# The LayerNorm scaling of a transformer tower moves from VectorE to ScalarE

## The chip, the cores and the metric

The kernel runs on one core of a Trainium2 chip. Its time is the device time of one execution in microseconds (us), from three timed runs. A core has TensorE (PE, matrix products and transposes into PSUM), VectorE (DVE), ScalarE (ACT), GpSimd (POOL) and SyncE (SP, which here only issues DMAs). Each works through its own instructions strictly in order and waits on semaphores for the others.

## The reference, cut to what matters

Eight batches of 512 tokens go through one tower of width 256:

```python
h = W[x] + 2.0 * lora_B @ lora_A[:, x]           # token embedding with a low-rank part
h = h + attention(layernorm(h))                  # 16 heads of 64, linear attention with cos/sin features
n = layernorm(h)
h = h + n @ W_ffn.T + b + n @ lilora.T

def layernorm(x, eps=1e-5):                      # no gain, no bias
    m, v = mean(x), var(x)
    return (x - m) / sqrt(v + eps)
```

All of it is in fp32. A product of two fp32 matrices is made of three products of halves: a rounded part `hi` and a remainder `lo` of each operand, hi*hi + lo*hi + hi*lo.

## The kernel before, in words

A batch is four tiles of 128 tokens; two tiles are a pair. The token rows are gathered by GpSimd's indirect DMAs two batches ahead. The program is software-pipelined by hand: during the attention of batch b (the loop over `c`, its four tiles), the same engines also prepare the first LayerNorm and the q, k, v projection of batch b+1 ("nxt"), and finish the second LayerNorm and the feed-forward of batch b-1 ("prev"). Batches 0 and 7 are written out, 1 to 6 run in a loop of two. There is no scheduler: the order on each engine is the order in which the functions are called.

A LayerNorm of one pair takes this path. VectorE makes statistics (`norm_stats`, L841: mean and variance in `ln_mv`). GpSimd adds epsilon and raises to the power -0.5 (`norm_rstd`, L315 to L324: `ln_ve`, `ln_rstd`). VectorE applies both to two tiles of 128x256 (`norm_apply`, L853 to L860) and raises the semaphore `s_y`. TensorE waits for it and transposes the pair (`turn_y`, L406, matmuls of L413). ScalarE copies out the rounded part (`y_hi`, L713), VectorE the remainder (`y_lo`, L862), and the projection (`qkv`, L417) or feed-forward (`ffn`, L525) follows.

The four transposes in a steady batch stand at fixed places of TensorE's stream (`between`, L569). The text names them so:

- place A, tile 0: pair 0 of `y1` of the next batch (L572). It stands right after `state(b, 0)` and `cross(b, 0, 1)`.
- place B, tile 1: pair 1 of `y1` of the next batch (L583).
- place C, tile 2: pair 0 of `y2` of the batch before (L575).
- place D, tile 3: pair 1 of `y2` of the batch before (L577).

Places A and B occur in batches 0 to 6 (seven times), C and D in batches 1 to 7 (seven times). The first batch's own `y1` and the last batch's own `y2` are turned outside the loop, at the start and at the tail.

Per tile c of the attention, ScalarE copies two halves of the heads out of PSUM (`heads_hi`, L722) and rounds the state (`state_hi`, L718), which waits for VectorE's masked state (`mask_state`, L932), which waits for TensorE's `state` (L503). VectorE masks four groups of attention weights (`mask`, L923) and makes the remainder of the heads (`heads_lo`, L944), which waits for `heads_hi`. `v_copy` (L662) empties the two PSUM banks of the projection. GpSimd also adds the bias of the feed-forward (`add_bias`, L303), straight behind the last `norm_rstd` of a batch.

Of the kernel before, what the change touches and what calls it, by code (L numbers as in the profile page):

```python
# [21 lines left out]
ALU = mybir.AluOpType  # L22
ACT = mybir.ActivationFunctionType

P = 128
# [30 lines left out]
N_CONST = C_TILE + C  # L56
# [49 lines left out]
def tower(nc, idx, table, wqkv, wo, wff, ld_t, lu_t, da, ua_t, lb_t, bias, consts, out):  # L106
    with ExitStack() as ctx:
# [30 lines left out]
        ln_rstd = [sb(f"ln_rstd{i}", [P, C]) for i in (1, 2)]  # L138
        V = sb("V", [P, C, HE])
# [57 lines left out]
        s_rstd = [sem(f"ln{i}_rstd") for i in (1, 2)]  # L197
        s_y = [sem(f"y{i}_ready") for i in (1, 2)]
# [89 lines left out]
        def _(pool):  # L288
# [26 lines left out]
            def norm_rstd(which, b, pair):  # L315
# [3 lines left out]
                cols = [cst[:, i:i + 1].to_broadcast([P, c.stop - c.start]) for i in (C_EPS, C_POWER)]  # L319
# [4 lines left out]
                                        ALU.pow).then_inc(s_rstd[which], 1)  # L324

# [332 lines left out]
        def _(act):  # L658
# [31 lines left out]

            def k_groups(b):
# [51 lines left out]
            copy(wqkv_hi[:, 1, :], raw_qkv[:, 1, :]).then_inc(s_whi, 1)  # L743
            y_hi(0, y1_hi, b0, 0)
            act.wait_ge(s_wdone, 1)
# [5 lines left out]
            def run(b, first, last):  # L751
# [25 lines left out]
                for c in range(C):  # L777
# [7 lines left out]
                    if c == 0:  # L785
                        left(6)
                    heads_hi(b, c, 0)
# [6 lines left out]
                    if c == 0:  # L794
                        if not last:
                            y_hi(0, y1_hi, nxt, 0)
                        left(7)
# [5 lines left out]
                    heads_hi(b, c, 1)  # L803
                    ahead(3)
# [6 lines left out]
            for part in range(3):  # L811
                y_hi(1, y2_hi, Batch(BATCHES - 1), part)
# [3 lines left out]
        def _(dve):  # L816
# [35 lines left out]

            def norm_apply(which, x, y, b, pair):  # L853
                dve.wait_ge(s_rstd[which], done(b, 2, pair + 1))

                part = tiles(b, pair, which == 1)
                for c in range(part.start, part.stop):
                    last = nc.vector.tensor_scalar(y[:, c, :], x[:, c, :], ln_mv[which][:, c, 0:1],  # L858
                                                   ln_rstd[which][:, c:c + 1], ALU.subtract, ALU.mult)
                last.then_inc(s_y[which], 1)  # L860
# [119 lines left out]
            norm_apply(0, h1[:, 0, :, :], y1, b0, 0)  # L980
# [3 lines left out]
            norm_apply(0, h1[:, 0, :, :], y1, b0, 1)  # L984
# [5 lines left out]
            def run(b, first, last):  # L990
# [8 lines left out]

                def apply(which, pair):  # L1000
                    if which == 0 and not last:
                        norm_apply(0, x1, y1, nxt, pair)
# [24 lines left out]
                for c in range(C):  # L1027
                    mask(b, c, 2)
                    mask(b, c, 3)
                    if c < 2:  # L1030
                        apply(0, c)
# [115 lines left out]
```

## Time and profile before

| | before |
|---|---|
| median of 3 runs | 412.8 us (412.7 to 413.07) |
| profiled execution, span | 411.1 us |
| around the span (412.8 - 411.1) | 1.7 us |
| PE busy | 384.1 us, 93% |
| DVE busy | 309.6 us, 75% |
| ACT busy | 181.0 us, 44% |
| POOL busy | 89.5 us, 22% |

The span is from the first to the last instruction of one execution taken with the profiler; the timed runs have no profiler and include a little before and after. The profile shows no time of its own for that execution beside the span. Busy times overlap between engines. The share that an engine is busy doesn't say what the time hangs on; for that one reads who waited for whom, and then the instructions in order of time around such a wait.

### The profile page before, as it was taken

What the parts mean: (1) busy time and instruction counts of PE and PEld (TensorE: products, weight loads), DVE (VectorE), ACT (ScalarE), POOL (GpSimd) and SP (SyncE); (2) the same over time, 40 slices, a digit from 0 to 9 for tenths busy, and PEclk for the clock granted to TensorE, in tenths of its full rate; (3) what the DMA queues carried; (4) which work ended last, traced back from release to release, by engine and by line L of the source; (5) the groups of instructions that cost most, each with busy time, mean ns of one, the idle gap of its engine ahead of it and who ended that gap; (6) DMA issues with size and microseconds to landing.
All of it is one profiled execution on the core that took longest, in us unless ns stands there. A gap on an engine that the chain in (4) does not pass through costs nothing.

```text
span 411.1 us, 8832 instructions
## 1 busy us (share of the span) xinstructions
PE 384.1 (93%) x3280; PEld 335.4 (82%) x3280; DVE 309.6 (75%) x639; ACT 181.0 (44%) x386; POOL 89.5 (22%) x137
## 2 busy tenths in 40 slices
PE   3288999999999999999999999999999999999995
PEld 1177788988799888988799788998789887998794
DVE  3648876789847996689939897489957898358993
ACT  2137565624535343544445345453446345352220
POOL 5810130005300341005300143004400013000331
PEclk9999999999999999999999999999999999999997
DMA  6600010001010010101010010100010000100002
GB/s 196 202 3 3 0 54 2 0 2 55 2 53 0 17 41 0 51 0 53 0 51 0 0 53 0 51 0 26 26 41 10 0 0 0 53 2 2 1 7 96
DMA packets 8260, 11.82 MB, mean 29 GB/s; under 512 B 1050, under 2 KB 6960, under 8 KB 8240
## 3 DMA queue, kind: packets, MB, share of 16 engines
q1 hardware_dynamic: 6288, 5.94, 4.3%
q0 software_dynamic: 1536, 4.33, 3.6%
q10 hardware_dynamic: 416, 1.28, 1.0%
q8 instruction: 13, 0.21, 0.2%
q14 instruction: 7, 0.06, 0.0%
HBM read 7.36 MB, written 4.19 MB: 28 GB/s over the span
## 4 chain that ended last, share of the span: by engine, by line
PE 89%; DVE 4%; POOL 3%; issue 1%; ACT 1%; DMA 1%; DVEq 0%; SPq 0%
PE ps L366 83%; PE ps L413 4%; DVE y L858 3%; POOL emb L298 2%; PE ps L392 2%; DMA idx_sb<-in_idx 1%; ACT k_group L660 1%; POOL k_group L330 0%; POOL q_group L330 0%; DVE y_lo L866 0%; DVE wqkv_lo L972 0%; ACT y_hi L660 0%; POOL ln_rstd L323 0%; DVE ln L845 0%; PE ps L397 0%
## 5 line engine op out<-in xcount | busy, mean ns | idle before, releaser
L929 DVE TENSOR_TENSOR wts<-ps,cst 128x512 f32<-128x512 f32 x128 | 82.0, 682 | 5.2 <-PE ps L366 5.1
L366 PE MATMUL ps<-wo_hi,at_hi 128*128 128x256 f32 x256 | 73.7, 288 | 0.0
L660 ACT ACTIVATE at_hi<-ps 128x512 fp32r<-128x512 f32 x64 | 38.2, 597 | 79.9 <-PE ps L366 79.2
L320 POOL TENSOR_TENSOR ln_ve<-ln_mv,cst 128x2 f32<-128x2 f32 (+1 forms) x33 | 7.3, 222 | 299.8 <-DVE ln_mv L850 299.8
L366 PE MATMUL ps<-wo_lo,at_hi 128*128 128x256 f32 x256 | 72.2, 282 | 0.0
L366 PE MATMUL ps<-wo_hi,at_lo 128*128 128x256 f32 x256 | 72.1, 282 | 0.0
L660 ACT ACTIVATE V<-ps 128x352 f32<-128x352 f32 (+1 forms) x96 | 43.2, 452 | 63.9 <-PE ps L366 63.8
L366 PE MATMUL ps<-wts,V 128*64 128x128 f32 x1024 | 70.0, 279 | 0.0
L366 PE MATMUL ps<-wqkv_hi,y_hi 128*128 128x352 f32 x192 | 67.2, 350 | 1.7 <-DVE y_lo L866 1.7
L366 PEld LDWEIGHTS ps<-wts,V 128*64 128x64 f32 x1024 | 54.6, 137 | 16.0 <-issue 13.4
L366 PE MATMUL ps<-wqkv_lo,y_hi 128*128 128x352 f32 x192 | 62.5, 326 | 0.0
L366 PE MATMUL ps<-wqkv_hi,y_lo 128*128 128x352 f32 x192 | 62.5, 326 | 0.0
L366 PEld LDWEIGHTS ps<-wo_hi,at_hi 128*128 128x128 f32 x256 | 48.3, 189 | 1.2 <-issue 0.3
L366 PEld LDWEIGHTS ps<-wo_hi,at_lo 128*128 128x128 f32 x256 | 48.3, 189 | 0.9
L366 PEld LDWEIGHTS ps<-wo_lo,at_hi 128*128 128x128 f32 x256 | 48.2, 188 | 0.0
L947 DVE TENSOR_TENSOR at_lo<-ps,at_hi 128x512 fp32r<-128x512 f32 x64 | 43.8, 684 | 5.0 <-ACT at_hi L660 5.0
L366 PEld LDWEIGHTS ps<-wqkv_hi,y_hi 128*128 128x128 f32 x192 | 36.8, 191 | 6.7 <-issue 3.8
L366 PE MATMUL ps<-q_head,k_group 128*128 128x512 f32 x128 | 41.2, 402 | 0.8 <-ACT k_group L660 0.8
L858 DVE TENSOR_SCALAR y<-h,ln_mv,ln_rstd 128x256 f32<-128x256 f32 x64 | 36.6, 612 | 2.3 <-POOL ln_rstd L323 2.3
L366 PEld LDWEIGHTS ps<-wqkv_hi,y_lo 128*128 128x128 f32 x192 | 36.9, 192 | 0.4
L366 PEld LDWEIGHTS ps<-wqkv_lo,y_hi 128*128 128x128 f32 x192 | 36.6, 191 | 0.0
L298 POOL DMA_INDIRECT emb<-in_table,idx_cur x32 | 32.0, 999 | 8.7 <-issue 8.7
(83 smaller groups left out, 594.5 us busy)
## 6 DMA issues: line engine op xcount, KB each, us to landing
out_h<-outb SPq DMA_DIRECT2D x7, 512.0 KB, 2.8
V<-in_wqkv ACTq DMA_DIRECT2D x1, 1056.0 KB, 5.0
outb<-in_wo SPq DMA_DIRECT2D x1, 1024.0 KB, 7.8
emb<-in_table,idx_cur POOLq DMA_INDIRECT x32, 2.8
raw_ff<-in_wff SPq DMA_DIRECT2D x1, 256.0 KB, 2.7
out_h<-outb SPq DMA_DIRECT2D x1, 256.0 KB, 2.1
out_h<-outb SPq DMA_DIRECT2D x2, 128.0 KB, 1.7
cst<-in_consts ACTq DMA_DIRECT2D x1, 198.5 KB, 2.7
```

The lines of the kernel that those rows point to most:

```text
L298: pool.indirect_dma_start(out=emb[:, b.parity, c, :], out_offset=None, in_=table, in_offset=bass.IndirectOffsetOnAxis(ap=idx_cur[:, b.pari ...
L320: nc.gpsimd.tensor_tensor(ln_ve[which][:, c], ln_mv[which][:, c, 1], cols[0], ALU.add).then_inc(s_ve[which], 1)
L366: return nc.tensor.matmul(*args, skip_group_check=True, **kw)
L392: last = nc.tensor.transpose(dst[:, c * P:(c + 1) * P], src(c), ident)
L413: last = nc.tensor.transpose(turned(which, b)[:, j * P:(j + 1) * P], y[:, c.start + i, k * P:(k + 1) * P], ident)
L660: return nc.scalar.activation(dst, src, ACT.Copy)
L858: last = nc.vector.tensor_scalar(y[:, c, :], x[:, c, :], ln_mv[which][:, c, 0:1], ln_rstd[which][:, c:c + 1], ALU.subtract, ALU.mult)
L929: tt(wts[:, c % 2, g * HG:(g + 1) * HG, :], ps[:, 5 + n % 2, :].rearrange("p (h t) -> p h t", t=P), causal.unsqueeze(1).to_broadcast([P, H ...
L947: tt(at_lo[:, i, c, :], heads_ps[:, i, :], at_hi[:, i, c, :].bitcast(F32), ALU.subtract)\
```

## The change

The two instructions of `norm_apply` go from VectorE to ScalarE. An activation computes func(scale * x + bias), here with the function Identity, scale = `ln_rstd` and bias = -mean * `ln_rstd`, both columns with one value for each partition. GpSimd makes the bias with two more small instructions for each pair: `ln_neg` = -mean ahead of the old two, and `ln_shift` = `ln_neg` * `ln_rstd` behind them, which waits for `ln_rstd` by semaphore. ScalarE waits for `ln_shift`. A few guards against overwriting are added. Work per LayerNorm is otherwise the same, and TensorE's stream isn't changed.

```diff
@@ norm_rstd, GpSimd
                 pool.wait_ge(s_mv[which], done(b, 2, pair + 1))
                 c = tiles(b, pair, which == 1)
-                cols = [cst[:, i:i + 1].to_broadcast([P, c.stop - c.start]) for i in (C_EPS, C_POWER)]
+                cols = [cst[:, i:i + 1].to_broadcast([P, c.stop - c.start]) for i in (C_EPS, C_POWER, C_MINUS)]
+                if which == 0 and (b.reg is not None or b.fixed > 0):
+                    pool.wait_ge(s_y[which], done(b + -1, 2, 2))
+                if which == 1 and (b.reg is not None or b.fixed > 0):
+                    pool.wait_ge(s_y[which], done(b + -1, 2, 2))
+                nc.gpsimd.tensor_tensor(ln_neg[which][:, c], ln_mv[which][:, c, 0], cols[2], ALU.mult)
                 nc.gpsimd.tensor_tensor(ln_ve[which][:, c], ln_mv[which][:, c, 1], cols[0],
                                         ALU.add).then_inc(s_ve[which], 1)
                 pool.wait_ge(s_ve[which], done(b, 2, pair + 1))
                 nc.gpsimd.tensor_tensor(ln_rstd[which][:, c], ln_ve[which][:, c], cols[1],
                                         ALU.pow).then_inc(s_rstd[which], 1)
+                pool.wait_ge(s_rstd[which], done(b, 2, pair + 1))
+                nc.gpsimd.tensor_tensor(ln_shift[which][:, c], ln_neg[which][:, c], ln_rstd[which][:, c],
+                                        ALU.mult).then_inc(s_shift[which], 1)
@@ ScalarE, new
+            def norm_apply(which, b, pair):
+                act.wait_ge(s_shift[which], done(b, 2, pair + 1))
+                act.wait_ge(s_lbs, 1)
+                if which == 0 and (b.reg is not None or b.fixed > 0):
+                    act.wait_ge(s_ytp[0], done(b + -1, 2, 2))
+                x, y = ((h1[:, b.parity, :, :], y1), (h2, y2))[which]
+                part = tiles(b, pair, which == 1)
+                for c in range(part.start, part.stop):
+                    last = nc.scalar.activation(y[:, c, :], x[:, c, :], ACT.Identity,
+                                                scale=ln_rstd[which][:, c:c + 1],
+                                                bias=ln_shift[which][:, c:c + 1])
+                last.then_inc(s_y[which], 1)
@@ ScalarE, start
+            norm_apply(0, b0, 0)
             y_hi(0, y1_hi, b0, 0)
+            norm_apply(0, b0, 1)
             act.wait_ge(s_wdone, 1)
@@ ScalarE, the loop over the tiles c of batch b
+                    if c == 1 and not last:
+                        norm_apply(0, nxt, 1)
+                    if c == 2 and not first:
+                        norm_apply(1, prev, 0)
                     heads_hi(b, c, 0)
                     if c < C - 1:
                         state_hi(b, c)
...
                     if c == 0:
                         if not last:
+                            norm_apply(0, nxt, 0)
                             y_hi(0, y1_hi, nxt, 0)
                         left(7)
...
                     heads_hi(b, c, 1)
+                    if c == 2 and not first:
+                        norm_apply(1, prev, 1)
                     ahead(3)
@@ ScalarE, tail
             for part in range(3):
+                norm_apply(1, Batch(BATCHES - 1), part)
                 y_hi(1, y2_hi, Batch(BATCHES - 1), part)
@@ VectorE: norm_apply and its calls are gone; in the loop over c
                     mask(b, c, 2)
                     mask(b, c, 3)
-                    if c < 2:
-                        apply(0, c)
-                    if c == 2:
-                        apply(1, 0)
                     if c < C - 1:
                         mask_state(b, c)
...
-                    if c == 2:
-                        apply(1, 1)
-                        if first:
+                    if c == 2 and first:
```

In the rows below, a line number is that of the kernel that they come from: L660 before is L672 after (the copy of ScalarE), L858 before is the apply of VectorE, L711 after is that of ScalarE, L929 before is L955 after (a mask).

ScalarE, loop batch, tile 0, before: from the first half of the heads (`at_hi`) on.

```order
L723 ISA
L660 ACTIVATE at_hi<-ps 128x4x128
L719 ISA
L660 ACTIVATE st_hi<-st_mask 128x256
L714 ISA
L660 ACTIVATE y1_hi<-ps 128x2x256
```

The same stretch after.

```order
L748 ISA
L672 ACTIVATE at_hi<-ps 128x4x128
L744 ISA
L672 ACTIVATE st_hi<-st_mask 128x256
L704 ISA
L707 REGISTER_ALU
L711 ACTIVATE y1<-h1,ln_shift1,ln_rstd1 128x256 x2
L672 ACTIVATE y1_hi<-ps 128x2x256
```

The two applies of place A now stand behind the rounding of the state (`st_hi`), where VectorE had them ahead of its own masking of the state.

ScalarE, loop batch, tile 2, before: from the end of tile 1 on.

```order
L660 ACTIVATE V<-ps 128x352
L723 REGISTER_ALU
L660 ACTIVATE at_hi<-ps 128x4x128
L719 REGISTER_ALU
L660 ACTIVATE st_hi<-st_mask 128x256
...
L660 ACTIVATE y2_hi<-ps 128x2x256
L723 REGISTER_ALU
L660 ACTIVATE at_hi<-ps 128x4x128
L663 REGISTER_ALU
L660 ACTIVATE V<-ps 128x352
```

The same stretch after.

```order
L672 ACTIVATE V<-ps 128x352
L704 REGISTER_ALU
L711 ACTIVATE y2<-h2,ln_shift2,ln_rstd2 128x256 x2
L748 REGISTER_ALU
L672 ACTIVATE at_hi<-ps 128x4x128
L744 REGISTER_ALU
L672 ACTIVATE st_hi<-st_mask 128x256
...
L672 ACTIVATE y2_hi<-ps 128x2x256
L748 REGISTER_ALU
L672 ACTIVATE at_hi<-ps 128x4x128
L704 REGISTER_ALU
L711 ACTIVATE y2<-h2,ln_shift2,ln_rstd2 128x256 x2
```

The applies of place C stand ahead of the tile's first copy of heads, and those of place D behind its second.

VectorE, loop batch, end of tile 2 and start of tile 3, before.

```order
L845 BN_STATS ln<-h 128x6 x2
L850 BN_AGGR ln_mv<-ln 128x2 x2
L866 TENSOR_TENSOR y_lo<-ps,y_hi 128x2x256
L945 REGISTER_ALU
L947 TENSOR_TENSOR at_lo<-ps,at_hi 128x4x128
L858 TENSOR_SCALAR y<-h,ln_mv,ln_rstd 128x256 x2
L926 REGISTER_ALU
L929 TENSOR_TENSOR wts<-ps,cst 128x512
```

The same stretch after.

```order
L880 BN_STATS ln<-h 128x6 x2
L885 BN_AGGR ln_mv<-ln 128x2 x2
L892 TENSOR_TENSOR y_lo<-ps,y_hi 128x2x256
L971 REGISTER_ALU
L973 TENSOR_TENSOR at_lo<-ps,at_hi 128x4x128
L952 REGISTER_ALU
L955 TENSOR_TENSOR wts<-ps,cst 128x512
```

The applies of place D are gone between the remainder of the heads (`at_lo`) and the masks of tile 3.

## Rows read from the trace of the kernel before

**Rows 1.** The profile's first part: busy us (share of the span), count of instructions.

```profile
PE 384.1 (93%) x3280; PEld 335.4 (82%) x3280; DVE 309.6 (75%) x639; ACT 181.0 (44%) x386; POOL 89.5 (22%) x137
```

**Rows 2.** Waits of PE: line, releaser, us in total, times, longest.

```profile
PE ps L413 <- DVE y L858: 8.6, 8, 3.8
```

**Rows 3.** Timeline of a loop batch, place A: start us, us, engine, line, operation [idle before].

```profile
178.94 0.73 DVE L858 TENSOR_SCALAR y<-h,ln_mv,ln_rstd 128x256 f32<-128x256 f32 x2
...
180.31 0.64 PE L366 MATMUL ps<-V,k_rep 128*32 128x256 f32 x8
...
180.88 0.66 PE L413 MATMUL ps<-cst,y 128*128 128x128 f32 x4
181.01 0.42 DVE L935 TENSOR_TENSOR st_mask<-ps,cst 128x256 f32<-128x256 f32 x1 [1.35 <-PE ps L366]
...
181.47 0.42 ACT L660 ACTIVATE st_hi<-st_mask 128x256 fp32r<-128x256 f32 x1 [0.45 <-DVE st_mask L935]
181.79 0.58 ACT L660 ACTIVATE y_hi<-ps 128x512 fp32r<-128x512 f32 x1
```

**Rows 4.** Timeline of batch 0, place A.

```profile
43.88 0.66 PE L413 MATMUL ps<-cst,y 128*128 128x128 f32 x4
44.02 0.42 DVE L935 TENSOR_TENSOR st_mask<-ps,cst 128x256 f32<-128x256 f32 x1 [0.73 <-PE ps L366]
```

**Rows 5.** Groups by line and shape: busy us, mean ns of one, idle before.

```profile
L858 DVE TENSOR_SCALAR y<-h,ln_mv,ln_rstd 128x256 f32<-128x256 f32 x64 | 36.6, 612 | 2.3 <-POOL ln_rstd L323 2.3
L660 ACT ACTIVATE st_hi<-st_mask 128x256 fp32r<-128x256 f32 x24 | 10.1, 419 | 19.9 <-DVE st_mask L935 19.9
...
L679 ACT ACTIVATE fk<-th,cst 128x64 f32<-128x64 f32 x8 | 2.8, 356 | 0.2
...
L681 ACT ACTIVATE fk<-th 128x64 f32<-128x64 f32 x8 | 2.0, 246 | 0.0
```

**Rows 6.** Timeline of a loop batch, from GpSimd's work for place C to place D.

```profile
194.66 0.19 POOL L320 TENSOR_TENSOR ln_ve<-ln_mv,cst 128x2 f32<-128x2 f32 x1 [1.11 <-DVE ln_mv L850]
194.92 0.72 POOL L323 TENSOR_TENSOR ln_rstd<-ln_ve,cst 128x2 f32<-128x2 f32 x1
...
195.12 0.60 ACT L660 ACTIVATE at_hi<-ps 128x512 fp32r<-128x512 f32 x1 [1.27 <-PE ps L366]
...
196.71 0.68 DVE L947 TENSOR_TENSOR at_lo<-ps,at_hi 128x512 fp32r<-128x512 f32 x1
...
197.33 0.60 PE L413 MATMUL ps<-cst,y 128*128 128x128 f32 x4
...
197.75 1.28 DVE L929 TENSOR_TENSOR wts<-ps,cst 128x512 f32<-128x512 f32 x2
...
198.95 0.74 DVE L845 BATCH_NORM_STATS2 ln<-h 128x6 f32<-128x256 f32 x2
...
200.12 0.19 POOL L320 TENSOR_TENSOR ln_ve<-ln_mv,cst 128x2 f32<-128x2 f32 x1 [4.48 <-DVE ln_mv L850]
...
201.05 2.56 POOL L311 TENSOR_TENSOR outb<-h,bias_sb 128x512 f32<-128x512 f32 x2
...
201.20 2.56 DVE L858 TENSOR_SCALAR y<-h,ln_mv,ln_rstd 128x256 f32<-128x256 f32 x2
202.74 0.50 PE L366 MATMUL ps<-q_group,st 128*128 128x256 f32 x2
...
203.91 0.63 PE L413 MATMUL ps<-cst,y 128*128 128x128 f32 x4 [0.67 <-DVE y L858]
```

**Rows 7.** Timeline of the start and of the tail, the ends of two chains.

```profile
20.78 1.09 PE L413 MATMUL ps<-cst,y 128*128 128x128 f32 x4 [3.82 <-DVE y L858]
...
23.54 0.63 PE L366 MATMUL ps<-wqkv_hi,y_hi 128*128 128x352 f32 x1 [1.67 <-DVE y_lo L866]
...
405.44 0.44 PE L413 MATMUL ps<-cst,y 128*128 128x128 f32 x2
```

**Rows 8.** Windows at the tail: stretch, length, busy us of each engine, granted clock, DMA share, GB/s.

```profile
404.60:405.50 0.90, 0.88 (x7) 0.82 (x7) 0.79 (x2) 0.00 (x0) 0.14 (x1) 1.00 0.00 0
406.80:408.50 1.70, 1.65 (x6) 1.35 (x6) 0.29 (x1) 0.00 (x0) 0.00 (x0) 0.50 0.22 77
```

More of the change, by code:

```diff
@@ L55 @@
 C_EPS, C_POWER, C_TILE = C_HALFPI + 1, C_HALFPI + 2, C_HALFPI + 3
-N_CONST = C_TILE + C
+C_MINUS = C_TILE + C
+N_CONST = C_MINUS + 1
 STEPS = [0, 4, 9, 12, 16, 20, 24, 28, 32]
@@ L138, in tower @@
         ln_rstd = [sb(f"ln_rstd{i}", [P, C]) for i in (1, 2)]
+        ln_neg = [sb(f"ln_neg{i}", [P, C]) for i in (1, 2)]
+        ln_shift = [sb(f"ln_shift{i}", [P, C]) for i in (1, 2)]
         V = sb("V", [P, C, HE])
@@ L197, in tower @@
         s_rstd = [sem(f"ln{i}_rstd") for i in (1, 2)]
+        s_shift = [sem(f"ln{i}_shift") for i in (1, 2)]
         s_y = [sem(f"y{i}_ready") for i in (1, 2)]
@@ L851, in norm_stats @@
                 last.then_inc(s_mv[which], 1)
[L853 to L860, printed above, removed]
             def y_lo(which, hi, lo, b, pair):
@@ L979, in _ @@
             add_lora(b0, 1)
-            norm_apply(0, h1[:, 0, :, :], y1, b0, 0)
             norm_stats(0, h1[:, 0, :, :], (s_h1, 2), b0, 1)
@@ L983, in _ @@
             y_lo(0, y1_hi, y1_lo, b0, 0)
-            norm_apply(0, h1[:, 0, :, :], y1, b0, 1)
             dve.wait_ge(s_ff, 16)
@@ L998, in stats @@
                         norm_stats(1, h2, (s_h2, done(prev, 2, pair + 1)), prev, pair)
-                def apply(which, pair):
-                    if which == 0 and not last:
-                        norm_apply(0, x1, y1, nxt, pair)
-                    if which == 1 and not first:
-                        norm_apply(1, h2, y2, prev, pair)
                 def lo(which, pair):
@@ L1074, in run @@
                         if last:
-                            norm_apply(1, h2, y2, b, 0)
                             add_attention(b, 1)
@@ L1082, in _ @@
             y_lo(1, y2_hi, y2_lo, e, 0)
-            norm_apply(1, h2, y2, e, 1)
             add_attention(e, 2)
@@ L1087, in _ @@
             add_ffn(e, 0)
-            norm_apply(1, h2, y2, e, 2)
             y_lo(1, y2_hi, y2_lo, e, 2)
@@ L1112, in constants @@
     a[:, C_POWER] = -0.5
+    a[:, C_MINUS] = -1.0
     return a
```

## The prediction

> **What bounds the kernel now.** I read the busy shares first, then who waited for whom on TensorE, then the timeline around each of its waits. TensorE is busy 93% of the span, VectorE 75%, ScalarE 44%, GpSimd 22% [rows 1]. So freeing VectorE brings nothing by itself; only what makes TensorE wait less, or more, counts. Of the operation that moves, the waits of TensorE show one line: its transposes waited for VectorE's apply 8.6 us in eight times [rows 2]. The longest, 3.8 us, is at the start [rows 7]; the other seven make 8.6 - 3.8 = 4.8 us, 0.69 us each. These are place D, once in each of batches 1 to 7; one of them shows 0.67 us [rows 6]. There two applies took 2.56 us while GpSimd's `add_bias` ran beside them from 201.05 to 203.61 [rows 6]; at place A two take 0.73 us [rows 3]. The mean of 612 ns over 64 [rows 5] mixes both.
>
> At place A TensorE doesn't wait: the applies were issued on VectorE at 178.94 and done at 179.67, and the transposes start at 180.88, right behind `state` [rows 3]. That is 1.21 us of slack, and it comes from VectorE doing the apply before it waits for `state`.
>
> **What one pair of applies costs on ScalarE.** The trace has no activation with two columns. The nearest is `st_hi`, the same 128x256, with immediates only: 0.42 us, and the next activation starts 0.32 us after it, so neighbours overlap by 0.10 [rows 3, 5]. A bias column shows in the Sin activations of 64 elements: 356 ns with it, 246 without, so 0.11 us [rows 5]. Two columns: 0.42 + 0.22 = 0.64 at most; I take 0.60 (the first of a pair may carry some of the 0.11 for other reasons), and 0.60 + 0.50 = 1.10 us for a pair. From below: the columns are free, 0.42 + 0.32 = 0.74 us. From above: two instructions of 0.82 us (a 128x512 copy takes 0.60 [rows 6], plus 0.22), 0.82 + 0.72 = 1.54 us. I stay near the `st_hi` row, as the shape is the same.
>
> The Trainium skill, "ScalarE: Activation LUTs", What ACT_TABLE_LOAD costs, says that each column operand adds about 93 ns to 186 ns + 0.833 ns per element. Its estimate for 256 elements and two columns is 0.586 us, 1.08 us a pair; the sum below would be 0.1 us lower. The trace's 0.11 for one column is close to it.
>
> **Place A, batches 0 to 6.** On ScalarE the applies now stand behind `st_hi`. That waits for VectorE's `st_mask`, and that for TensorE's `state`, which is the work directly ahead of the transposes. So TensorE, done with `state`, waits for a round trip: `st_mask` from 181.01, `st_hi` from 181.47, first apply from 181.79, pair done at 181.79 + 1.10 = 182.89, and TensorE starts 0.15 us after a release (applies end 203.76, transposes 203.91 [rows 6]): 183.04 instead of 180.88, so 2.16 us. Nothing on TensorE can go ahead of the transposes. The columns themselves were ready long before; this wait is one of order, not of data. Batch 0 has the same shape: transposes at 43.88, `st_mask` at 44.02 [rows 4], against 180.88 and 181.01. Seven times 2.15 = **15.1 us**. Bounds: pair 0.74 gives 1.80 each, 12.6; pair 1.54 gives 2.60, 18.2.
>
> **Place B, batches 0 to 6.** The applies wait for GpSimd's four small instructions, ahead of tile 1's first heads copy. I add `ln_neg` and `ln_shift` at 0.2 us each (an addition of the same shape takes 0.19, the power 0.72 [rows 6]; bounds 0.1 and 0.72 each). The heads copy then comes some 2 us late, the masks of tile 2 about 0.9 us late, but I find TensorE more than 1 us behind each of these. Cost 0; if that cover is thinner than I read it, 0.1 to 0.3 us a batch.
>
> **Places C and D.** The gain should come here, since the 2.56 us are gone from VectorE. But C's applies stand ahead of the heads copy. GpSimd starts at 194.66 [rows 6]; neg 0.19, eps 0.26, power 0.78, shift 0.20 bring 196.09; the pair 196.14 to 197.24; the transposes can start at 197.39 against 197.33: 0.06 us. The heads copy starts at 197.14 instead of 195.12. On VectorE `at_lo` starts 0.63 us behind it (197.77, before 196.71), and the masks 1.04 us behind that (197.75 - 196.71 [rows 6]), so 198.81, before 197.75. Everything queued behind the waiting `at_lo` slips with it: the statistics for D start at 198.95 + 1.06 = 200.01, GpSimd starts at 200.12 + 1.06 = 201.18, ends 1.43 later at 202.61; the pair 202.66 to 203.76; transposes at 203.91. Before: 203.91. So two delays eat the whole gain: D still waits about 0.6 us, and the term for batches 1 to 6 is **0**. Bounds: short pairs save 0.36 us twice, which gives back the 0.67 in full, -4.0 in six batches; GpSimd's two at 0.72 would add 1 us at C and again on the way to D, but that is far from the 0.19 row; I take +0.5 a batch as the upper end, +3.0.
>
> Batch 7 has no projection of a next batch; output projections stand between, and the slack is larger. I take 0.5 of its 0.7 us as gained: **-0.5**.
>
> **Start and tail.** At the start the first transposes, at 20.78 [rows 7], come later by neg and shift, 0.4 us, and by 1.10 - 0.73 = 0.37 us: 0.8. The first projection, at 23.54, was held by a weight remainder and `y_lo` on VectorE, which now are done earlier for want of applies; some 0.3 is won back. **+0.5** (0 to +1.0). At the tail the last transposes at 405.44 [rows 7] stand behind feed-forward matmuls that keep TensorE busy 0.88 of 0.90 us [rows 8]: **0** (to +0.5).
>
> **Sum.** 15.1 + 0 + 0 - 0.5 + 0.5 + 0 = 15.1 us. The profiled execution spans 411.1 us, so 426.2; the median of the timed runs lies 1.7 us above it, so 427.9, and I say 428.
>
> **Rivals.**
>
> 1. *The clock falls in the new wait.* At the tail TensorE had two waits of about 1 us near each other and then ran at a granted clock of 0.50, against 1.00 before [rows 8], that is 1.2 instead of 2.4 GHz. The new wait is 2.15 us in one piece, in every batch. For it: it is longer than each of those. Against: they were two in a row with little work between, while work is dense on both sides of place A, and the 0.67 us at D leave no mark. The price from rows: 7 times the work that fits into some 4 us at half speed, about 1.9 us lost each time (my estimate from the first matmuls behind 23.54 [rows 7], of 352 columns, which start 0.29 us apart, where later ones start 0.16 apart). If all seven waits do it: 428 + 13 = 441. If three do: 434.
>
> 2. *The activations are cheap.* Pair 0.74 us: place A 12.6, D gives back 4.0 + 0.7 in batch 7, start 0.2: 411.1 + 12.6 - 4.7 + 0.2 = 419.2, plus 1.7 = 421. Against it stands the 0.11 us of one column.
>
> 3. *Not slower: the collision at D is the whole story.* If TensorE got `y1` at place A before 180.88, only D would change, 7 times -0.69 = -4.8, and the time were 408. It decides at one point: ScalarE's pair at place A would have to end before 180.7, but it stands behind `st_hi`, whose input is made from the matmuls that end there. Only if `state` were not really the last work ahead of the transposes could this be. The Trainium skill, "GPSIMD Engine Reference", Specifications, has GpSimd share its SBUF interfaces with VectorE, in contention with VectorE instructions in a two-port mode or with two SBUF inputs; the 2.56 against 0.73 us agree. By that rule alone the change is a gain of the size of this case.
>
> 4. *The slip of C reaches further.* The remainder of tile 2's second heads half comes at about 202.3 and the state product that needs it starts at 202.74 [rows 6]. If each step of the chain is 0.1 us longer, D waits 1.2 us instead of 0.6 and B adds 0.2: +5 us, 433.
>
> **How the numbers follow.** The forecast's case (425 to 431) 0.60, the clock 0.18, cheap activations 0.09, the longer slip 0.08, not slower 0.05. The likeliest is 428. The range goes down to 423, which leaves out the third case and half of the second, and up to 434, which holds the longer slip and the clock case with three drops. What a measurement of this kernel can tell from no change is about 0.2%, 0.8 us. All cases but the third are slower: 0.95; within 0.2% 0.01, faster 0.04.
>
> **What would show it.** In the waits of TensorE, transposes waiting for ScalarE's apply: seven near 2.1 us at tile 0 and seven of at most 0.8 at tile 3; an apply of about 0.6 us; in a loop batch `st_hi` ending right where the first apply of `y1` starts; the statistics for D a good 1 us later against their batch; VectorE busy some 37 us less with no gain from it; GpSimd's `ln_neg` and `ln_shift` near 0.2 us. It would be wrong if no wait stood at tile 0, if the granted clock fell behind it, or if the wait at tile 3 were gone.

## The result and the profile after

The changed kernel takes 434.6 us (median of 4 runs, 433.2 to 437.0), the kernel before 412.9 us (412.7 to 413.1) beside it: a ratio of 1.053, 95% interval 1.050 to 1.056. I had predicted 428, 423 to 434. The direction and the place were right, the size was too small by 6.6 us. The runs of the changed kernel spread over 3.8 us, those of before over 0.4. The mean granted clock of TensorE goes with it: 0.975, 0.979, 0.984 and 0.984 of full speed in the runs of 437.0, 435.2, 434.0 and 433.2 us. The profiled execution is the slowest of the four (437.0 us, span 435.2), and the books below are made against it.

The busy shares in the changed kernel:

```profile
PE 394.1 (91%) x3280; PEld 343.9 (79%) x3280; DVE 277.9 (64%) x575; ACT 211.6 (49%) x450; POOL 99.8 (23%) x203
```

Its waits of TensorE (line waited for, releaser, us in total, times, longest):

```profile
PE ps L425 <- ACT y L711: 22.9, 14, 5.7
```

VectorE is freed of 31.7 us against [rows 1], and the kernel is slower all the same. The wait of the transposes has grown from 8.6 to 22.9 us [rows 2]: 5.7 at the start, seven of 2.07 at place A, and the remaining 2.7 us in six at place D. And TensorE is busy 10 us longer with the same 3280 matmuls: each must have taken longer somewhere.

Place A in batch 3, the timeline (start us, us, engine, line, operation [idle before]), which answers to [rows 3]:

```profile
191.81 0.64 PE L378 MATMUL ps<-V,k_rep 128*32 128x256 f32 x8
...
192.52 0.42 DVE L961 TENSOR_TENSOR st_mask<-ps,cst 128x256 f32<-128x256 f32 x1 [1.99 <-PE ps L378]
...
192.98 0.42 ACT L672 ACTIVATE st_hi<-st_mask 128x256 fp32r<-128x256 f32 x1 [0.45 <-DVE st_mask L961]
193.30 1.07 ACT L711 ACTIVATE y<-h,ln_shift,ln_rstd 128x256 f32<-128x256 f32 x2
...
194.52 0.69 PE L425 MATMUL ps<-cst,y 128*128 128x128 f32 x4 [2.07 <-ACT y L711]
...
195.86 0.41 PE L378 MATMUL ps<-wo_hi,at_hi 128*128 128x256 f32 x1
...
196.08 0.41 PE L378 MATMUL ps<-wo_hi,at_lo 128*128 128x256 f32 x1
196.29 0.41 PE L378 MATMUL ps<-wo_lo,at_hi 128*128 128x256 f32 x1
```

The chain is the predicted one, link by link: state, `st_mask`, `st_hi`, the pair in 1.07 us, transposes. From state to transposes it takes 2.71 us where it took 0.57 [rows 3], so 2.14 more. What comes behind it isn't in the prediction's sum: matmuls of 256 columns start 0.21 us apart, and each takes 0.41, where such a one takes 0.28 and starts 0.12 apart elsewhere. Windows of 4 us behind the transposes of place A in the seven batches (stretch, length, busy us of each engine, granted clock, DMA share, GB/s):

```profile
48.40:52.40 4.00, 4.00 (x34) 3.54 (x35) 2.19 (x4) 1.66 (x3) 0.00 (x0) 1.00 0.00 0
92.60:96.60 4.00, 3.89 (x18) 3.63 (x18) 2.00 (x4) 0.60 (x1) 0.00 (x0) 0.58 0.00 0
143.40:147.40 4.00, 3.85 (x18) 3.69 (x18) 2.04 (x4) 0.60 (x2) 0.00 (x0) 0.57 0.02 4
194.40:198.40 4.00, 3.88 (x18) 3.65 (x18) 2.01 (x4) 0.60 (x1) 0.00 (x0) 0.57 0.00 0
245.20:249.20 4.00, 3.81 (x20) 3.48 (x21) 2.09 (x4) 0.65 (x2) 0.00 (x0) 0.62 0.00 0
296.10:300.10 4.00, 3.79 (x22) 3.52 (x24) 2.28 (x5) 0.66 (x2) 0.00 (x0) 0.66 0.00 0
347.00:351.00 4.00, 3.85 (x24) 3.57 (x26) 2.57 (x5) 0.61 (x2) 0.00 (x0) 0.69 0.00 0
```

In batches 1 to 6 the granted clock is 0.57 to 0.69, so most of the stretch ran at 1.2 instead of 2.4 GHz; in batch 0 it stayed at 1.00 behind the same wait. This is the first rival. The Trainium skill, "TensorE: Matmul & The Clock Gate", HAM oscillation — how this bites in real kernels, describes a kernel in which waits for DMAs between bursts of matmuls throttle the clock again each time; those waits are longer than this one. Here 2.07 us were enough in six of seven batches, and in batch 0 they weren't.

The start, which answers to [rows 7]:

```profile
18.76 1.29 POOL L328 TENSOR_TENSOR ln_neg<-ln_mv,cst 128x2 f32<-128x2 f32 x1
18.78 1.23 DVE L998 TENSOR_TENSOR wqkv_lo<-V,wqkv_hi 128x1056 fp32r<-128x1056 f32 x1
20.02 0.18 POOL L329 TENSOR_TENSOR ln_ve<-ln_mv,cst 128x2 f32<-128x2 f32 x1
...
22.56 1.09 PE L425 MATMUL ps<-cst,y 128*128 128x128 f32 x4 [5.69 <-ACT y L711]
...
25.16 0.63 PE L378 MATMUL ps<-wqkv_hi,y_hi 128*128 128x352 f32 x1 [1.50 <-DVE y_lo L892]
```

VectorE's remainder of the weights moved forward into the place of the applies, and now runs beside GpSimd's first small instruction: `ln_neg` takes 1.29 us instead of about 0.2. In the kernel before the same collision stood behind the first pair's rstd, where only the second pair felt it:

```profile
21.57 1.23 DVE L972 TENSOR_TENSOR wqkv_lo<-V,wqkv_hi 128x1056 fp32r<-128x1056 f32 x1
21.73 1.11 POOL L320 TENSOR_TENSOR ln_ve<-ln_mv,cst 128x2 f32<-128x2 f32 x1 [1.86 <-DVE ln_mv L850]
```

The Trainium skill, "GPSIMD Engine Reference", Specifications, has GpSimd contend with VectorE instructions that have two SBUF inputs; `wqkv_lo` is one, and both rows agree.

Place D in batch 3:

```profile
216.23 0.19 POOL L328 TENSOR_TENSOR ln_neg<-ln_mv,cst 128x2 f32<-128x2 f32 x1 [5.01 <-DVE ln_mv L885]
...
217.65 1.09 ACT L711 ACTIVATE y<-h,ln_shift,ln_rstd 128x256 f32<-128x256 f32 x2 [1.91 <-POOL ln_shift L335]
...
218.88 0.63 PE L425 MATMUL ps<-cst,y 128*128 128x128 f32 x4 [0.48 <-ACT y L711]
```

The wait is 0.48 us, before 0.67 [rows 6].

The books, from the start times of the same transposes in both profiled executions:

| stretch | before | after | more | of it |
|---|---|---|---|---|
| to place A of batch 0 | 43.88 | 48.36 | 4.48 | start 2.35, A 2.13 |
| on to place A of batch 1 | 42.22 | 44.35 | 2.13 | A 2.13 |
| on to place A of batch 6 | 236.89 | 254.44 | 17.55 | 5 x (A 2.13 + clock 1.59 - D 0.21) |
| on to the last transposes | 82.45 | 83.10 | 0.65 | clock about 1.5, D and batch 7 about -0.85 |
| on to the end | 5.66 | 4.95 | -0.71 | last matmuls at the full clock |
| span | 411.1 | 435.2 | 24.1 | |

The start's 2.35 us is read from TensorE's first product of `q_head` and `k_group`, at 41.37 against 39.02. The 1.59 us of the clock are what is left of the 3.51 us that each of these five batches takes longer; the last fall, counted up to place D of batch 6, makes 1.5. Two kernels below check the 1.59: where the wait is filled and the clock stays, a batch takes 49.3 us instead of 50.9, so 1.6; against the one with the wait of 1.58 us it is 1.5. The clock's share is 5 x 1.59 + 1.5, about 9.4 us. Without it the span would be 425.8 and the time 427.6.

### The profile page after: what moved, and what is told of

The parts are those of the page before. It is cut to its first block, busy times and chain, and to the rows that moved or that the text cites. A ratio compares the mean times of both kernels' runs of the same rounds, so it can differ in the third digit from the quotient of the medians.

```text
span 435.2 us, 8958 instructions
## 1 busy us (share of the span) xinstructions
PE 394.1 (91%) x3280; PEld 343.9 (79%) x3280; DVE 277.9 (64%) x575; ACT 211.6 (49%) x450; POOL 99.8 (23%) x203
## 3 DMA queue, kind: packets, MB, share of 16 engines
q10 hardware_dynamic: 416, 1.29, 1.0%
## 4 chain that ended last, share of the span: by engine, by line
PE 73%; DVE 7%; POOL 7%; ACT 6%; issue 5%; DMA 1%; ACTq 0%; DVEq 0%; POOLq 0%; SPq 0%
PE ps L378 67%; PE ps L425 4%; ACT y L711 4%; POOL ln_rstd L332 2%; POOL emb L302 2%; DVE ln L880 2%; DVE wts L955 2%; PE ps L404 2%; ACT at_hi L672 2%; DVE at_lo L973 1%; POOL ln_neg L328 1%; DVE ln_mv L885 1%; DVE st_mask L961 1%; POOL ln_shift L335 1%; DMA idx_sb<-in_idx 1%
## 5 line engine op out<-in xcount | busy, mean ns | idle before, releaser
L955 DVE TENSOR_TENSOR wts<-ps,cst 128x512 f32<-128x512 f32 x128 | 81.9, 682 | 5.4 <-PE ps L378 5.2
L328 POOL TENSOR_TENSOR ln_neg<-ln_mv,cst 128x2 f32<-128x2 f32 (+1 forms) x33 | 7.5, 227 | 311.7 <-DVE ln_mv L885 311.7
L378 PE MATMUL ps<-wo_hi,at_hi 128*128 128x256 f32 x256 | 76.3, 298 | 0.0
L378 PE MATMUL ps<-wo_lo,at_hi 128*128 128x256 f32 x256 | 74.9, 293 | 0.0
L378 PE MATMUL ps<-wo_hi,at_lo 128*128 128x256 f32 x256 | 74.8, 292 | 0.0
L672 ACT ACTIVATE V<-ps 128x352 f32<-128x352 f32 (+1 forms) x96 | 43.0, 450 | 52.0 <-PE ps L378 51.9
L672 ACT ACTIVATE at_hi<-ps 128x512 fp32r<-128x512 f32 x64 | 37.8, 591 | 59.3 <-PE ps L378 59.1
L711 ACT ACTIVATE y<-h,ln_shift,ln_rstd 128x256 f32<-128x256 f32 x64 | 35.0, 592 | 54.8 <-POOL ln_shift L335 54.7
L378 PEld LDWEIGHTS ps<-wo_hi,at_hi 128*128 128x128 f32 x256 | 51.5, 201 | 1.4 <-issue 0.3
L378 PEld LDWEIGHTS ps<-wo_hi,at_lo 128*128 128x128 f32 x256 | 51.5, 201 | 1.2
L378 PEld LDWEIGHTS ps<-wo_lo,at_hi 128*128 128x128 f32 x256 | 51.5, 201 | 0.0
L425 PE MATMUL ps<-cst,y 128*128 128x128 f32 x128 | 21.6, 294 | 22.9 <-ACT y L711 22.9
L425 PEld LDWEIGHTS ps<-cst,y 128*128 128x128 f32 x128 | 15.3, 149 | 29.5 <-issue 29.1
```

Source lines behind the costliest of these rows:

```text
L328: nc.gpsimd.tensor_tensor(ln_neg[which][:, c], ln_mv[which][:, c, 0], cols[2], ALU.mult)
L378: return nc.tensor.matmul(*args, skip_group_check=True, **kw)
L425: last = nc.tensor.transpose(turned(which, b)[:, j * P:(j + 1) * P], y[:, c.start + i, k * P:(k + 1) * P], ident)
L672: return nc.scalar.activation(dst, src, ACT.Copy)
L711: last = nc.scalar.activation(y[:, c, :], x[:, c, :], ACT.Identity, scale=ln_rstd[which][:, c:c + 1], bias=ln_shift[which][:, c:c + 1])
L955: tt(wts[:, c % 2, g * HG:(g + 1) * HG, :], ps[:, 5 + n % 2, :].rearrange("p (h t) -> p h t", t=P), causal.unsqueeze(1).to_broadcast([P, H ...
```

## Experiments

Every time is a median. Each ratio is to the kernel before on the same chip: 412.7 us for place A earlier, the first filling, place A alone, and B and C behind the heads; 412.8 for the second filling, the shorter wait, all orders mended and the first edit of the start; 412.2 for the other four. "Period" is the time from one batch's transposes at place A to the next one's: 47.4 us in the kernel before, 50.9 in the changed one.

**Place A, on ScalarE but earlier.** One call moved:

```diff
                     if c == 0:
                         left(6)
+                    if c == 0 and not last:
+                        norm_apply(0, nxt, 0)
                     if c == 1 and not last:
...
                         if not last:
-                            norm_apply(0, nxt, 0)
                             y_hi(0, y1_hi, nxt, 0)
```

> The changed kernel with one call moved: ScalarE's applies of place A stand ahead of tile 0's first heads copy instead of behind the rounding of the state. My theory (the order at place A costs seven waits of 2.07 us, and the clock that falls behind six of them about 1.6 us each) expects no wait at tile 0, a granted clock near 0.995, and 434.6 - 14.9 - 8 to 9.6, that is 410 to 413 us. The rival, that the time after the wait is lost for another cause that goes with the applies on ScalarE or the extra work of GpSimd, expects the low clock to stay and about 420 us.

Measured: 413.9 us, ratio 1.003 (1.002 to 1.004), clock 1.000. Its waits:

```profile
PE ps L425 <- ACT y L711: 9.0, 8, 5.7
```

In batches 1 to 6 no wait is left at A; batch 0 keeps 0.55 us of its 2.07. The rest of these 9.0 us is the start and D. With the waits 20.7 of the 21.7 us are gone, the clock's share too. ScalarE as such costs next to nothing; the place in its stream does. The time is 0.9 us above what I had expected. I had taken 8 to 9.6 us for the clock off the median, but that is the share of the slowest run; the median's is about 7 (an estimate: 434.6 - 427.6). And the wait left in batch 0 adds 0.55.

**The same order on VectorE.** The kernel before, with one call moved:

```diff
-                    if c < 2:
+                    if c == 1:
                         apply(0, c)
...
                     if c < C - 1:
                         mask_state(b, c)
+                    if c == 0:
+                        apply(0, c)
```

> The kernel before, with only one edit: VectorE's two applies of place A stand behind its masking of the state instead of ahead of it. If the delay at place A is one of order and not of the engine: the transposes wait for st_mask to end (181.43 - 180.88 = 0.55), the pair (0.73) and the release (0.15), 1.3 to 1.45 us, seven times: 412.8 + 9.5 = 422, with the clock at 1.00, as behind the wait of 1.58. If ScalarE itself were the cause, the time would stay within 1 us of 412.8.

Measured: 422.0 us, ratio 1.023 (1.022 to 1.025).

```profile
PE ps L413 <- DVE y L858: 17.6, 15, 3.8
```

17.6 - 3.8 - 4.8 (D, as before) = 9.0 us, 1.28 at A in each of seven batches: expected 1.3 to 1.45. The granted clock stays at 1.00 behind each of them. At the tail, which this edit leaves alone, the last six matmuls also run at the full clock, 0.12 us apart, behind the same waits of 1.02 and 0.93 us as in the kernel before, where the clock was 0.50 [rows 8]:

```profile
416.58 0.39 PE L366 MATMUL ps<-wff_hi,y_hi 128*128 128x256 f32 x1 [0.93 <-DVE y_lo L866]
```

The delay comes from putting the apply behind an instruction that waits for `state`; the engine only sets its size.

**The wait filled with work.** Ahead of A's transposes TensorE gets 16 matmuls (first kernel) or three fp32 ones (second) whose product nobody reads. The edit of the second:

```diff
+                for n in (512, 512, 192) if fill else ():
+                    mm(misc[:, 0:n], wqkv_hi[:, 0, 0:P].bitcast(F32), wqkv_lo[:, 0, 0:n].bitcast(F32), start=True, stop=True)
+                turn_y(which, y, b, pair)
```

> The changed kernel, and TensorE fills the wait at place A with 16 matmuls of 256 columns into the PSUM bank that the transposes then overwrite (their product is used by nobody). The wait for ScalarE stays as long as it was. If the clock falls because TensorE idles there, the granted clock stays near 1.00 through tile 0, and the time is 434.6 less some 8 to 9.6, 425 to 427 us. If the clock falls for another cause, or the time behind the wait is lost in another way, it stays at 434 to 437 us.

> The changed kernel with three matmuls of fp32 halves (512, 512 and 192 columns, into a PSUM bank that the transposes then overwrite) on TensorE in the wait of place A. They are extra work whose result is not used. The first filling used 16 short matmuls and brought a stop of 2.3 us at the loop's back edge; this one adds 3 instructions per batch instead of 16, so that stop should be gone if the size of the loop was its cause. If the clock falls because TensorE has nothing to do behind place A: granted clock 1.00 behind place A in every batch, batch periods of 49.1 to 49.4 us in place of 50.9, median 425 to 427. If the time behind place A is lost to something else (a queue, the late work of the other engines), the periods stay at 50.8 and the median at 434.

Measured: 434.5 and 435.4 us, no gain in either. The traces show why this doesn't speak against the clock. From the waits of TensorE in the first:

```profile
PE ps L425 <- ACT y L716: 8.5, 7, 5.7
...
PE ps L378 <- issue: 4.3, 2, 2.3
```

and of its DMA queues (packets, MB, share of 16 engines):

```profile
q8 instruction: 31, 0.51, 0.5%
```

The wait at A is gone and the clock behind it 1.00, with periods of 49.3 us where nothing else happens. In its place TensorE stops for 2.3 us in batch 2 and 2.1 in batch 4, each time where the loop of two batches starts anew, waiting for no semaphore, and the clock falls behind that stop: in batch 2 it is 0.61 and 0.54 in the two windows behind it.

```profile
172.00:174.00 2.00, 0.31 (x2) 0.32 (x3) 0.28 (x2) 0.00 (x0) 0.00 (x0) 1.00 0.38 130
174.00:176.00 2.00, 2.00 (x10) 2.00 (x9) 0.00 (x0) 0.46 (x1) 0.00 (x0) 0.61 0.43 140
176.00:178.00 2.00, 2.00 (x9) 1.93 (x8) 0.34 (x1) 0.63 (x2) 0.00 (x0) 0.54 0.00 0
```

The queue of instructions moved 31 packets, 13 in the kernels before and after. The second filling was meant to avoid this by fewer instructions and didn't: TensorE's 3280 matmuls became 3322 (3392 in the first), and that brought the same 31 packets and two stops of 2.4 us. Behind the first of them the clock falls, behind the second, from about 273.7 to 276.2, it doesn't:

```profile
275.00:277.00 2.00, 0.85 (x5) 0.85 (x6) 0.00 (x0) 0.00 (x0) 0.00 (x0) 1.00 0.73 249
277.00:279.00 2.00, 2.00 (x15) 1.98 (x14) 0.00 (x0) 1.10 (x3) 0.00 (x0) 1.00 0.08 21
```

In both kernels the stops take back what the filling gives, so their times alone settle nothing.

**The filling, with the program's length kept.** Six products of the output projection are left out in each batch but the last, first alone (`thin`), then with the three fillers (`fill3`).

```diff
-                    for x, v in ((0, 0), (1, 0), (0, 1)):
+                    drop = (b.reg is not None or b.fixed < BATCHES - 1) and (k == 3 or (k == 5 and c < 2))
+                    for x, v in ((0, 0), (0, 1)) if drop else ((0, 0), (1, 0), (0, 1)):
```

> The changed kernel, with six of the 96 products of the output projection left out in each batch but the last (remainder of the heads times rounded weights, slab 3 of all tiles and slab 5 of the first two). It is the base for the next kernel. Six matmuls of 256 columns start 0.12 us apart, so 0.72 us less in each of seven batches, 5.0 us: 429.6, with the clock falling behind place A as often as in the changed kernel. By the rival, that the fall depends on how the work lies around the wait: anything from 420 (no falls) to 430.

> The kernel just described with the three fp32 fillers (2.1 us of work whose result is unused) in the wait of place A. The program on TensorE is then as long as in the changed kernel, so the 2.4 us stop at the loop's back edge should be gone. If the clock falls because TensorE has nothing to do for 2.07 us: clock 1.00 behind place A in all batches, periods of 48.6 us, 9.6 us less than the kernel without the fillers: 420 to 421. If the cause of the slow stretch is elsewhere: as without the fillers. If the stop at the back edge has nothing to do with the length of the program: it stays at 2.4 us in two batches and the time is 428 to 430.

Measured: 430.3 without the fillers (ratio 1.044, 1.043 to 1.046) and 423.1 with them (1.027, 1.025 to 1.029): more work, and 7.2 us less. Windows behind A of batches 1, 3 and 4, without the fillers:

```profile
91.80:95.80 4.00, 4.00 (x22) 3.67 (x23) 2.02 (x4) 0.60 (x1) 0.00 (x0) 0.61 0.00 0
...
192.40:196.40 4.00, 4.00 (x38) 3.62 (x37) 2.48 (x4) 1.20 (x2) 0.00 (x0) 1.00 0.00 0
241.10:245.10 4.00, 4.00 (x22) 3.64 (x22) 2.21 (x4) 0.60 (x1) 0.00 (x0) 0.57 0.00 0
```

and with them, where all six loop batches read 1.00:

```profile
91.80:95.80 4.00, 4.00 (x39) 3.62 (x36) 2.65 (x5) 1.20 (x2) 0.00 (x0) 1.00 0.00 0
...
189.20:193.20 4.00, 4.00 (x39) 3.62 (x38) 2.54 (x5) 1.20 (x2) 0.00 (x0) 1.00 0.00 0
237.90:241.90 4.00, 4.00 (x39) 3.62 (x38) 2.49 (x5) 1.20 (x2) 0.00 (x0) 1.00 0.00 0
```

The periods without fillers are 50.3, 50.3, 48.7, 50.3 and 48.7 us; with them 48.7 to 48.8 in all five. A filled wait and an idle wait cost the same as long as the clock stays, and a fall costs 1.57 us. So it is TensorE's idleness that lets the clock fall, and 7.2 us are 4.6 falls; the profiled execution without fillers has four and is 6.2 us longer than the one with them. The stop at the loop's edge is gone too (3280 matmuls, 13 packets), with the same fillers in the same place: it hangs on how many instructions the program has, not on the fillers. By what way it does is not shown. My 9.6 us were too many because the unfilled kernel falls in only some of the batches.

**A shorter wait.** One of A's two applies goes ahead of the heads (the argument `only` picks the tile), the other stays.

```diff
+                    if c == 0 and not last:
+                        norm_apply(0, nxt, 0, only=0)
                     if c == 1 and not last:
...
-                            norm_apply(0, nxt, 0)
+                            norm_apply(0, nxt, 0, only=1)
```

> The changed kernel with one of the two applies of place A put ahead of tile 0's first heads copy, the other left behind the rounding of the state. The wait at place A should be 2.07 - 0.50 = about 1.57 us, seven times; without any fall of the clock that gives 434.6 - 7 x 0.5 - 9.6 = 421.5. If the clock falls as often behind a wait of 1.57 as behind 2.07: 431. If it falls in about half of the batches, as in the two variants with 2.07 us: 426. My theory, that a longer wait makes a fall likelier, says 422 to 426.

Measured: 424.0 us, ratio 1.028 (1.026 to 1.029), clock 0.999.

```profile
PE ps L425 <- ACT y L711: 19.5, 14, 5.7
```

19.5 - 5.7 - 2.7 at D = 11.1, or 1.58 us at A, and the clock doesn't fall once; its periods are 48.8 to 49.0 us. Taking 0.5 us off each wait saves 10.6 us instead of 3.5. My sum without any fall, 421.5, took 9.6 us for the clock off the median; with the 7 us that the median holds it is 424.1.

**Only place A on ScalarE; places B and C behind the heads.** In the first kernel all other applies are back on VectorE, where they stood before. Against the kernel before, VectorE loses those of place A alone:

```diff
-                    if c < 2:
-                        apply(0, c)
+                    if c == 1:
+                        apply(0, 1)
                     if c == 2:
                         apply(1, 0)
```

In the second, the changed kernel, ScalarE's first copy of heads moves ahead of two calls:

```diff
+                    heads_hi(b, c, 0)
                     if c == 1 and not last:
                         norm_apply(0, nxt, 1)
                     if c == 2 and not first:
                         norm_apply(1, prev, 0)
-                    heads_hi(b, c, 0)
```

> Only the applies of place A are on ScalarE, where the change has them; all others are back on VectorE at their old places (GpSimd still makes the bias column for all). My theory expects nearly all of the loss from this part alone: seven waits near 2.1 us (14.9), the fallen clock (8 to 9.6), the old wait of 0.69 at place D, and hardly anything at the start: 436 to 439 us, a little above the whole change. The rival, that the loss is spread over all places, expects under 425.

> The changed kernel with the applies of places B and C behind the tile's first heads copy instead of ahead of it. Place A is untouched. My theory of place D (the late heads copy of tile 2 delays VectorE's masks and statistics by about 1 us, and eats what D gained) expects the wait at D, 0.46 us, to vanish in batches 1 to 6: 434.6 - 2.8, about 432 us. The rival, that D waits for GpSimd's longer chain alone, expects 0.46 us still there and 434.6.

Measured: 427.0 us (1.034, 1.032 to 1.036) and 427.8 us (1.037, 1.034 to 1.041), 9 and 4 us less than expected. Their waits:

```profile
PE ps L425 <- ACT y L711: 14.5, 7, 2.1
PE ps L425 <- DVE y L884: 4.0, 1, 4.0
```

and

```profile
PE ps L425 <- ACT y L711: 20.2, 8, 5.7
```

The seven waits at A are as before, 2.07 each. Two things made me miss. The wait at D is gone in both. In the second that is what I expected, and shows that the late heads held it up. In the first, D has its applies on VectorE, and GpSimd's two extra instructions push `add_bias` back so that the pair collides less:

```profile
161.27 1.69 DVE L884 TENSOR_SCALAR y<-h,ln_mv,ln_rstd 128x256 f32<-128x256 f32 x2
161.31 0.20 POOL L335 TENSOR_TENSOR ln_shift<-ln_neg,ln_rstd 128x2 f32<-128x2 f32 x1
161.46 2.64 POOL L315 TENSOR_TENSOR outb<-h,bias_sb 128x512 f32<-128x512 f32 x2
```

1.69 us where it was 2.56 [rows 6]. And the clock falls in only every second batch: the periods alternate, 48.8 and 50.4 us in the first, 48.7 and 50.3 in the second, with the same wait in each; the long ones are batches 2 and 4, and the clock falls in 6 too.

**All orders mended.** The two moves together:

```diff
+                    if c == 0 and not last:
+                        norm_apply(0, nxt, 0)
+                    heads_hi(b, c, 0)
                     if c == 1 and not last:
                         norm_apply(0, nxt, 1)
                     if c == 2 and not first:
                         norm_apply(1, prev, 0)
-                    heads_hi(b, c, 0)
...
                         if not last:
-                            norm_apply(0, nxt, 0)
```

> The changed kernel with the applies of place A ahead of tile 0's first heads copy and those of places B and C behind the first heads copy of their tiles. By the theory (the order on ScalarE is all): no wait at A, no wait at D, clock 1.00, and only the start 2.3 us late. Period 47.37 - 0.67 = 46.70 at best; 413.9 (A early alone) less six times 0.45 gives 411.2. By the rival, that the waits at D only move to another place: 413.5 to 414.

Measured: 409.9 us, ratio 0.993 (0.992 to 0.994), 2.9 us faster than the kernel before. Only the start's wait and one short one, 0.55 us at place A of batch 0, are left:

```profile
PE ps L425 <- ACT y L711: 6.2, 2, 5.7
```

The period is 46.6 to 46.7 us, 0.7 less than before. This is the gain that the change brings in a batch once no order stands against it: about the 0.67 us of D. The time is 1.3 us below what I had expected: against place A earlier alone (47.35 us a batch) it gains 0.7 a batch where its wait at D was only 0.46. Where the other 0.2 come from isn't shown.

**The start.** Both kernels are the one just shown, with one edit. First, VectorE's remainder of the weights stands ahead of the statistics of the second pair:

```diff
-            norm_stats(0, h1[:, 0, :, :], (s_h1, 2), b0, 1)
             weight_lo(2, wqkv_lo, raw_qkv, wqkv_hi, slice(1, KD)).then_inc(s_wdone, 1)
+            norm_stats(0, h1[:, 0, :, :], (s_h1, 2), b0, 1)
```

Second, it stays where it was and waits for GpSimd's first `ln_shift`:

```diff
+            dve.wait_ge(s_shift[0], 1)
             weight_lo(2, wqkv_lo, raw_qkv, wqkv_hi, slice(1, KD)).then_inc(s_wdone, 1)
```

> The same, and at the start VectorE's remainder of the qkv weights stands ahead of the statistics of the second pair, so that it doesn't run beside GpSimd's first ln_neg, ln_ve and rstd. If GpSimd's first ln_neg took 1.29 us because that remainder ran beside it, ln_neg now takes about 0.2 us, the first projection comes at about 23.9 instead of 25.2, and the whole is 1 to 2 us faster than without this edit: 409.5 to 410.5, faster than both kernels. If the 1.29 us has another cause (a first use of an instruction, say), ln_neg keeps 1.2 us and the time stays at 411.

> The fastest order so far (A ahead of the heads, B and C behind them), and at the start VectorE's remainder of the qkv weights waits until GpSimd has made the first pair's ln_shift. If what costs at the start is this remainder beside a GpSimd instruction (1.29 us for ln_neg beside it, 1.92 instead of 0.95 us for the gather when it was put earlier), no GpSimd instruction of the first pair is stretched: transposes at about 21.4 instead of 22.55, first projection at 23.9 instead of 25.1, in all 1.0 to 1.5 us less: 408.4 to 408.9. If the remainder is then late for the first projection: no gain, 409.9.

Measured: 409.7 us for the first (no gain), 408.2 us for the second, ratio 0.990 (0.989 to 0.992). In the first the remainder met the gather instead, which took 1.92 us where it takes 0.95, and so the rest came as late:

```profile
17.61 1.25 DVE L999 TENSOR_TENSOR wqkv_lo<-V,wqkv_hi 128x1056 fp32r<-128x1056 f32 x1
17.76 1.92 POOL L302 DMA_INDIRECT emb<-in_table,idx_cur  x1 [0.30 <-issue]
...
19.69 0.21 POOL L328 TENSOR_TENSOR ln_neg<-ln_mv,cst 128x2 f32<-128x2 f32 x1
```

In the second it meets an instruction of the second pair, which has time:

```profile
18.64 0.21 POOL L328 TENSOR_TENSOR ln_neg<-ln_mv,cst 128x2 f32<-128x2 f32 x1
...
20.12 1.26 DVE L999 TENSOR_TENSOR wqkv_lo<-V,wqkv_hi 128x1056 fp32r<-128x1056 f32 x1 [1.36 <-POOL ln_shift L335]
...
20.18 1.24 POOL L329 TENSOR_TENSOR ln_ve<-ln_mv,cst 128x2 f32<-128x2 f32 x1
21.36 1.08 PE L425 MATMUL ps<-cst,y 128*128 128x128 f32 x4 [4.59 <-ACT y L711]
```

The transposes come at 21.36 instead of 22.56. Whatever GpSimd runs beside `wqkv_lo` takes some 1.0 us longer; three places of it are now seen (`ln_neg`, the gather, `ln_ve`). With this the changed kernel is 4.0 us faster than before, 1.1 more than without this edit.

## Why the prediction missed

- **The clock**, the step that failed. The sum put it at nothing. I had it as a rival with a chance of 0.18 and kept it out of the likeliest case, because "work is dense on both sides" and 0.67 us at D left no mark; the range held three falls. The prediction named the fall as a sign of being wrong, and it came. Neither reason held: the work is as dense in the changed kernel and the clock falls, and the new wait is three times that of D. The price, predicted as 1.9 us a fall, is 1.5 to 1.6. I had taken it from matmuls at the start, 0.29 us apart, whose granted clock reads 1.00 in the trace, so it doesn't show them as a fall of the clock. Six of seven fell in the profiled run, which with 9.4 us makes the difference between 427.6 and 437.0. For the median of 434.6 it would be four to five falls (an estimate: 7.0 / 1.57), more than the three of the range; the spread of the runs, 3.8 us, is what two or three falls make.
- **The start**: 0.5 us predicted, 2.35 measured. I had counted the longer chain (0.8) and a gain for the weights, and not what the instruction that moves up would run beside. First transposes +1.78 us, first projection +1.62. The other 0.7 us come from TensorE speeding up later: matmuls of 352 columns start 0.29 us apart up to the 12th before and up to the 17th after, and 0.16 from there on; five times 0.13 is 0.65. The granted clock reads 1.00 all along in both, so what holds them back isn't shown.
- **Place A**: 2.15 us predicted, 2.13 measured, seven times. The pair, 1.10 predicted, is 1.07 to 1.09 us; the mean of one apply over 64 is 592 ns. The Trainium skill, "ScalarE: Activation LUTs", What ACT_TABLE_LOAD costs, gives by its figures the estimate of 0.586 us, and that is nearer than my 0.60. The second rival (a free column) falls, and so does the third: `state` is the last work ahead of the transposes, and the wait is there.
- **Places C and D**: the mechanism is as predicted. C is just in time (212.50, pair ended at 212.34), and D waits 0.48 us where I had about 0.6. That makes -0.2 a batch where I had 0. Putting the applies of B and C behind the heads removed the wait, so it was held up by that slip. The fourth rival (a longer slip) falls. Batch 7 gave 0.7 instead of 0.5.
- **Place B**: 0 predicted, and no wait is seen there.
- **The tail**: 0 predicted, -0.71 measured. The idle time ahead is the same 0.93 us, but the last six matmuls run at the full clock (0.12 us apart, 0.21 before). This isn't the change's doing: the same two waits stand at the tail of all fourteen profiled kernels, with the applies on either engine, and the last six matmuls are all slow (0.21) in two of them, the kernel before and the first edit of the start, partly slow in the first two fillings, and fast in the other ten. So the fall of [rows 8], on which the rival rested, is one that comes and goes with equal waits, and this part of the difference is luck.

Without the clock the forecast of 427.9 met 427.6, but not by being right everywhere: the start was 1.85 us too low, D, batch 7 and the tail together some 2 too high. That the two met is luck. VectorE was freed of 31.7 us where I had named 37.

## What to carry to other kernels

Moving an operation to an idler engine changes whose queue it stands in. Ask for each place what the instruction ahead of it waits for: if that is work which the consumer itself has just finished, the consumer will idle for a full round trip, however free the engine is. Then price the idle time twice, once as waiting and once for the clock behind it: here a wait of 2.07 us cost up to 3.7, while one of 1.58 us cost only itself. And where instructions move up in a queue because others left it, look at what they now run beside on the other engines.

## What the runs showed that I had not expected

- The same wait of 2.07 us is followed by a fall of the clock in some batches and not in others: 6 of 7 in the profiled run of the changed kernel, 4 of 7 where six products are left out, every second one where D doesn't wait, never behind 1.28 or 1.58 us, never in batch 0. Of four stops of 2.1 to 2.4 us at the loop's edge three brought a fall, and the two waits of 1.0 and 0.9 us at the tail brought one in some kernels and none in most. What decides between equal waits these runs don't settle.
- A few more matmuls in TensorE's loop (six a batch are enough) brought stops of 2.1 to 2.4 us where the loop starts anew, with 31 instruction packets instead of 13. Matmuls that are "free" because they fill a wait can cost more than the wait.
- GpSimd's instruction of 2 elements and its gather both take about 1.0 us longer beside a VectorE subtraction of 1056 elements from two SBUF inputs. A longer GpSimd instruction (`add_bias`) in turn slows VectorE's applies from 0.73 to 2.56 us [rows 6].
